# Two transformer layers on one core: attention and routing of each layer as one written-out pipeline over tiles of three images

## The chip, the cores and the metric

The kernel runs on one core of one Trainium2 chip. A core has five engines that run their own instruction queues and meet only at semaphores: TensorE (PE, with its weight loads, PEld), VectorE (DVE), ScalarE (ACT), GpSimd (POOL) and SyncE (SP, which here issues most DMAs). TensorE writes only to PSUM, which has eight banks of 512 fp32 columns. The metric is the time of one execution in microseconds, of which several are taken; smaller is better.

## The reference, cut to what matters

```python
# tokens: 32 images of 3x96x96, patches of 16x16 -> 36 tokens + 1 class token = 37 rows of 256
out = concat([cls, patches @ W.T + b], 1) + pos_enc
# layer 0 and layer 1, each:
x = layernorm(h)                        # over 256, no scale
q, k, v = x @ Wq, x @ Wk, x @ Wv        # 16 heads of 16, causal within an image
q, k = rope(q), rope(k)
h = h + softmax(mask(q @ k.T / 4)) @ v @ Wo   (+ bo in layer 1)
# layer 0: n = layernorm(h); h = n + h; experts see layernorm(n) * gamma + beta,
#          8 experts, the best 2 of a row's router logits
# layer 1: experts and a causal convolution see layernorm(h); 4 experts, skip, zero and relu choices
```

All in fp32. The scheme is read from the kernel and its reference: the residual stream h stays in SBUF for the whole run.

## The kernel before, in words

The 32 images are grouped by threes (G = 3) into NT = 11 tiles of W = 111 rows (the last has two images). The program is a sequence of stages, and each stage is a loop over the 11 tiles with two buffers:

- Tokens (lines 244 to 318): six products (K = 128) per tile, the patches and their weights in the space of the last two experts; VectorE adds position and bias (L293). All engines but TensorE first wait for 16 constant loads (L258).
- Stage A (lines 326 to 483): statistics and norm on VectorE, the root on GpSimd (L406, L410), two transposes (L466), the q, k, v products (L480), copies by ScalarE (L449, L451), rotation on VectorE (L393, L383) and GpSimd (L425) to a scratch area of SBUF.
- Stage B (lines 490 to 615): q and k transposed (L591); the transposed k spread with a head mask over eight heads' blocks by ScalarE, VectorE and GpSimd (L532, L555); the causal mask as a bf16 product (L603), then per image and half a product of all 128 rows with 296 columns (L610); VectorE takes maxima (L574) and subtracts (L579).
- Stage C (lines 618 to 754): Exp (L671), eight transposes (L731), copies (L663, L664), v spread by image on GpSimd (L716), 16 products for 16 heads (L751), reciprocal and scaling (L653, L659).
- Stage D with routing (lines 757 to 831 and `route`, 869 to 1034): the output projection (L828), residual, one or two layer norms, the rows for the experts (L1001 copies them), the router's logits (L1018, copied at L996). `paired` interleaves projection and routing with a lag of five tiles.

Between stages `a_over`, `b_over` and `c_over` wait for the whole of the stage before. Then the choice of experts, the experts (L1528, L1557) and, ahead of layer 1, the fetch of the experts' outputs (L1637), added into h on VectorE (L1654, L1656). The order of the work on each engine is the order in which its queue is written; semaphores only count.

Of the kernel before, what the change touches and what calls it, by code (L numbers as in the profile page):

```python
# [49 lines left out]
SCR = max(SC, H * VW)  # L50
SCALE = DK ** -0.5
EPS = 1e-5
ACT_HEADS = 4


A_COLS = 2 * D + 4 * W + 12 * D
C_COLS = 2 * HH * 128 + 2 * H * VW + 2 * HH * G
B_COLS = A_COLS + 4 * D + 8 * W
WORK = B_COLS + 2 * SC
# [4 lines left out]
def build(nc, patches, tok_w, rows, ident, rope, headmask, imgmask, causal, selq, tri, cumtri,  # L64
          thresholds, iota, pair_tile, padding, wqkv, wo, router, router_bias, gate_up, down,
          gate_up1, down1, conv, out):
# [69 lines left out]
    with ctx:  # L136
# [6 lines left out]
        scr = sb("scr", [128, NT * SCR])  # L143
        v_all = sb("v_all", [W, NT * D])
        wqkv_sb = sb("wqkv_sb", [128, 2, 3 * D])
        wo_sb = sb("wo_sb", [128, 2, D])
        router_sb = sb("router_sb", [128, 2, 2, E])
        rows_sb = sb("rows_sb", [W, 5, D])
        ident_sb = sb("ident_sb", [128, 128])
        rope_sb = sb("rope_sb", [W, 2, DK])  # L150
        headmask_sb = sb("headmask_sb", [128, HH])
        imgmask_sb = sb("imgmask_sb", [W, G + 2])
        causal_f = sb("causal_f", [Q, HH * Q])
        selq_f = sb("selq_f", [Q, 128])
        causal_sb = sb("causal_sb", [Q, HH * Q], bf16)
        selq_sb = sb("selq_sb", [Q, 128], bf16)
        tri_sb = sb("tri_sb", [W, W])
        cumtri_sb = sb("cumtri_sb", [128, E * E])
        thr_sb = sb("thr_sb", [128, MAXT])
        iota_sb = sb("iota_sb", [128, ROWS])  # L160
        pair_tile_sb = sb("pair_tile_sb", [W, NK])
        padding_sb = sb("padding_sb", [128, 2, NS])
        rbias_sb = sb("rbias_sb", [W, E])
        conv_sb = sb("conv_sb", [128, 2, KC + 1])
# [3 lines left out]
        halfneg = sb("halfneg", [W, 1])  # L168
        epsv = sb("epsv", [W, 1])
        spare = sb("spare", [W, 7])  # L170
        stats = [sb(f"stats{s}", [W, 6]) for s in range(2)]
        mv = [sb(f"mv{s}", [W, 2]) for s in range(2)]
        veps = [sb(f"veps{s}", [W, 1]) for s in range(2)]
        rstd = [sb(f"rstd{s}", [W, 1]) for s in range(2)]
        stats2 = [sb(f"stats2{s}", [W, 6]) for s in range(2)]
        mv2 = [sb(f"mv2{s}", [W, 2]) for s in range(2)]
        veps2 = [sb(f"veps2{s}", [W, 1]) for s in range(2)]
        rstd2 = [sb(f"rstd2{s}", [W, 1]) for s in range(2)]
# [24 lines left out]
        consts_in = sem("consts_in")  # L203
# [20 lines left out]
        def part(engine):  # L224

            def add(f):
# [4 lines left out]
        norms_start = []  # L231
        first_rows = []
        project = {}
        V, P, A, T = nc.vector, nc.gpsimd, nc.scalar, nc.tensor


        CONSTS = [(rows_sb[:, :, :], rows), (ident_sb[:, :], ident), (rope_sb[:, :, :], rope),
                  (headmask_sb[:, :], headmask), (imgmask_sb[:, :], imgmask), (causal_f[:, :], causal),
                  (selq_f[:, :], selq), (tri_sb[:, :], tri), (cumtri_sb[:, :], cumtri),
                  (thr_sb[:, :], thresholds), (iota_sb[:, :], iota), (pair_tile_sb[:, :], pair_tile),  # L240
                  (padding_sb[:, :, :], padding), (router_sb[:, :, :, :], router),
                  (rbias_sb[:, :], router_bias), (conv_sb[:, :, :], conv)]

        @part("sync")
        def _(sp):
            half = NF // 2 * D
            sp.dma_start(tokw[:, 0:half], tok_w[:, 0:half]).then_inc(tokw_in[0], 16)

            def load(t, s, k):
                if later(t, 3):  # L250
                    sp.wait_ge(tok_done, t - 2)
                sp.dma_start(patch[s], patches[ds(t, 1), :, :].rearrange("a p n -> (a p) n")).then_inc(patch_in[s], 16)
            load(0, 0, 0)
            sp.dma_start(tokw[:, half:], tok_w[:, half:]).then_inc(tokw_in[1], 16)
            for t in range(1, 3):
                load(t, t, 0)
# [1479 lines left out]
```

## Time and profile before

| what | us |
|---|---|
| median of 3 runs (600.9 to 602.32) | 601.13 |
| the profiled execution | 602.49 |
| its span | 600.7 |
| busy: PE / DVE / POOL / ACT | 505.3 / 333.5 / 315.7 / 232.2 |

The busy time of an engine is the sum over its instructions. The granted TensorE clock is given as a share of the higher of its two levels, so 0.50 is the lower; its mean over the span was 0.903.

### The profile page before, as it was taken

The numbers are of one execution on the slowest core, as the hardware profiler recorded it, in microseconds if no ns is written. First come the engines' busy times: TensorE is split into PE (matmuls) and PEld (weight loads), VectorE is DVE, ScalarE is ACT, GpSimd is POOL, SyncE is SP. The second block draws the span as 40 slices with busy tenths as digits, with TensorE's granted clock in tenths as the row PEclk, the third lists the DMA queues.
The fourth block names the chain that finished last, engine by engine and source line by source line (L and its number), as shares of the span: only waits on it lengthen the run. The fifth ranks groups of instructions, "written<-read, shape, count | busy, mean of one in ns | idle before, by whom it ended". The sixth has DMA issues, their size and how long they took to land.

```text
span 600.7 us, 10978 instructions
## 1 busy us (share of the span) xinstructions
PE 505.3 (84%) x3070; PEld 295.9 (49%) x3071; DVE 333.5 (56%) x897; ACT 232.2 (39%) x515; POOL 315.7 (53%) x517
## 2 busy tenths in 40 slices
PE   6599979989894169999999991867799899789996
PEld 5484434469674123434444440433344897645654
DVE  0136767975777843334334331788799356464533
ACT  0003445745443024333433430323566345654441
POOL 0016976877574023334434411457685477468884
PEclk9799988999955569999999997899799599899999
DMA  4369800000011201111111101240000000000000
GB/s 164 110 232 420 348 1 2 0 1 0 9 35 43 71 27 37 45 35 43 37 43 35 45 26 54 71 148 12 1 1 1 2 0 1 2 0 24 15 23 21
DMA packets 15189, 32.78 MB, mean 55 GB/s; under 512 B 4056, under 2 KB 9159, under 8 KB 14006
## 3 DMA queue, kind: packets, MB, share of 16 engines
q1 hardware_dynamic: 13046, 26.62, 12.6%
q0 software_dynamic: 2112, 5.79, 3.1%
q8 instruction: 14, 0.23, 0.2%
q14 instruction: 17, 0.14, 0.1%
HBM read 27.05 MB, written 5.36 MB: 54 GB/s over the span
## 4 chain that ended last, share of the span: by engine, by line
PE 62%; DVE 12%; issue 8%; POOL 8%; DMA 4%; SPq 3%; ACT 2%; DVEq 1%; POOLq 0%; ACTq 0%
PE psum L1528 19%; PE psum L1557 10%; PE psum L610 6%; PE psum L751 6%; PE psum L315 4%; PE psum L731 4%; PE psum L1537 3%; PE psum L480 3%; SPq L258 2%; DMA scr<-expert_outputs 2%; PE psum L828 2%; PE psum L1518 2%; DVE work L574 2%; POOL rstd L410 2%; DVE work L555 2%
## 5 line engine op out<-in xcount | busy, mean ns | idle before, releaser
L1528 PE MATMUL psum<-w_gu,work 128*64 (+1 forms) x264 | 129.2, 614 | 3.3 <-ACT work L1339 2.1
L1528 PE MATMUL psum<-scr,work 128*64 128x512 f32 x176 | 86.6, 616 | 0.0
L1303 POOL DMA_INDIRECT expert_outputs<-work,dst_u x22 | 34.7, 1576 | 72.0 <-DVE work L1411 72.0
L555 POOL TENSOR_TENSOR work<-work,headmask_sb 128x296 f32<-128x296 f32 x66 | 53.3, 836 | 21.8 <-ACT work L525 21.8
L1557 PE MATMUL psum<-w_dn,work 128*64 (+1 forms) x264 | 63.4, 383 | 0.8 <-ACT work L1364 0.8
L1528 PEld LDWEIGHTS psum<-w_gu,work 128*64 128x64 f32 (+1 forms) x264 | 37.4, 154 | 53.0 <-issue 48.7
L480 PE MATMUL psum<-wqkv_sb,work 128*111 128x512 f32 (+1 forms) x176 | 62.2, 499 | 0.3 <-ACT work L439 0.3
L1364 ACT ACTIVATE work<-psum 128x512 f32<-128x512 f32 (+1 forms) x33 | 19.1, 578 | 101.0 <-PE psum L1537 101.0
L610 PE MATMUL psum<-work 128*37 128x296 f32 x264 | 54.4, 455 | 2.4 <-DVE work L555 2.4
L406 POOL TENSOR_TENSOR veps<-mv,epsv 111x1 f32<-111x1 f32 x22 | 9.6, 435 | 73.8 <-DVE mv L351 73.2
L716 POOL TENSOR_TENSOR work<-v_all,imgmask_sb 111x256 f32<-111x256 f32 x66 | 38.5, 613 | 17.6 <-PE psum L751 17.6
L1557 PEld LDWEIGHTS psum<-w_dn,work 128*64 128x64 f32 (+1 forms) x264 | 37.1, 150 | 17.1 <-issue 4.9
L1450 DVE SCALAR_TENSOR_TENSOR work<-psum,work 128x512 f32<-128x512 f32 x22 | 16.5, 751 | 49.2 <-PE psum L1528 49.2
L315 PE MATMUL psum<-w_gu 128*111 128x256 f32 x132 | 33.1, 418 | 12.1 <-DVE h L293 7.2
L480 PEld LDWEIGHTS psum<-wqkv_sb,work 128*111 128x111 f32 x176 | 30.0, 180 | 26.6 <-issue 23.4
L1557 PE MATMUL psum<-scr,work 128*64 128x256 f32 x176 | 42.6, 385 | 0.0
L425 POOL TENSOR_TENSOR work<-work,rope_sb 111x256 f32<-111x256 f32 x44 | 38.6, 898 | 1.5 <-ACT work L449 1.4
L1297 POOL DMA_INDIRECT work<-expert_inputs,src_u x22 | 22.3, 1012 | 30.7 <-DVE work L1442 23.0
L751 PE MATMUL psum<-work 111*37 111x51 f32 x704 | 35.9, 220 | 0.0
L610 PEld LDWEIGHTS psum<-work 128*37 128x37 f32 x264 | 21.8, 122 | 27.9 <-issue 10.8
L315 PEld LDWEIGHTS psum<-w_gu 128*111 128x111 f32 x132 | 25.8, 197 | 18.7 <-DVE h L293 7.6
L751 PEld LDWEIGHTS psum<-work 111*37 111x37 f32 x704 | 33.0, 122 | 2.2 <-issue 0.4
(176 smaller groups left out, 1020.9 us busy)
## 6 DMA issues: line engine op xcount, KB each, us to landing
w_gu<-gate_up SPq DMA_DIRECT2D x9, 1024.0 KB, 14.0
w_dn<-down SPq DMA_DIRECT2D x9, 512.0 KB, 15.4
w_gu<-patches SPq DMA_DIRECT2D x11, 333.0 KB, 3.0
scr<-expert_outputs SPq DMA_DIRECT2D x10, 222.0 KB
wqkv_sb<-wqkv SPq DMA_DIRECT2D x2, 768.0 KB, 6.0
expert_inputs<-scr SPq DMA_DIRECT2D x11, 111.0 KB
out<-work SPq DMA_DIRECT2D x10, 111.0 KB
w_gu<-tok_w SPq DMA_DIRECT2D x2, 384.0 KB, 3.8
```

What stands on the lines that cost most here:

```text
L315: mm = T.matmul(bank[s][0:W, 0:D], patch[s][:, c * W:(c + 1) * W], tokw[:, c * D:(c + 1) * D], start=c == 0, stop=c == NF - 1)
L425: ins = P.tensor_tensor(o[:, :, a, :], x[:, :, 1 - a, :], sn[:, a, :].unsqueeze(1).broadcast_to([W, 2 * H, DK // 2]), ALU.mult)
L480: mm = T.matmul(b_[s][0:W, 0:w_], xnT[s][:, c * W:(c + 1) * W], wqkv_sb[:, c, o:o + w_], start=c == 0, stop=c == 1)
L555: ins = eng.tensor_tensor(b4[:, b, first:HH, :], k3[:, b, :].unsqueeze(1).broadcast_to([128, n_, Q]), headmask_sb[:, first:HH].unsqueeze(2 ...
L610: mm = T.matmul(sbank(s, b)[f * HALF:f * HALF + Q, 0:HH * Q], qkT[s][:, f * W + b * Q:f * W + (b + 1) * Q], kblk[s][:, k0:k0 + HH * Q], st ...
L716: ins = P.tensor_tensor(v4(s)[:, :, b, 0:DK], v_all[:, ds(t * D, D)].rearrange("p (h d) -> p h d", d=DK), imgmask_sb[:, b:b + 1].unsqueeze ...
L731: mm = T.transpose(tpb(s, j // 4)[0:W, (j % 4) * 128:(j % 4) * 128 + SR], pr[s][:, j * W:(j + 1) * W], ident_sb[0:SR, 0:SR])
L751: mm = T.matmul(ob(s)[f * HALF:f * HALF + Q, hd * VW:(hd + 1) * VW], prT[s][:, p0:p0 + Q], vblk[s][:, v0:v0 + VW], start=True, stop=True)
L1297: pool.indirect_dma_start(xin[s], None, xn_d[:, :], bass.IndirectOffsetOnAxis(src_u[:, i:i + 1], 0)).then_inc(xi[s], 16)
L1303: pool.indirect_dma_start(ys_d[:, :], bass.IndirectOffsetOnAxis(dst_u[:, i:i + 1], 0), yv[s], None).then_inc(ys[s], 16)
L1528: mm = T.matmul(b_[r0:r0 + HR, :], xT[s][:, c * R + r0:c * R + r0 + HR], w_, start=c == 0, stop=c == 1)
L1557: mm = T.matmul(yb[r0:r0 + HR, 0:D], hT[:, c * R + r0:c * R + r0 + HR], w_, start=c == 0, stop=c == 3)
```

## The change: what it does

- Every stage of a layer's attention and routing becomes a function of one tile. For each engine one written-out list of steps calls them: in step i a function works on tile i minus its offset (0 to 10 in layer 0, -2 to 7 in layer 1). The token products and their addition are functions of layer 0's list. There is no wait for a whole stage any more.
- PSUM: one bank for one purpose (tokens, xT and v share bank 0; q, k bank 1; their transposes 2; scores 3 and 4; transposed probabilities 5; outputs and their transposes 6; projection, router rows and logits 7), each with a wait for its last reader.
- Scores: k is masked only for even and odd heads of a pair (`pairmask`), and each product uses 32 rows of the array (one pair of heads), one half of the output rows and 74 columns.
- The norm ahead of attention moves to ScalarE (scale and shift), v's spreading to ScalarE straight from PSUM, the rotation's products to VectorE and its addition to GpSimd; gamma, beta, the bias and the sums of fetched outputs go to GpSimd. Layer 0's second norm is computed from the first one's statistics. There is no scratch area; the routed rows are kept in place.
- Constants: two blocks, `early` and `late`, instead of 16 arrays. Weights and patches alternate on SP's queue. The fetch ahead of layer 1 has four buffers (RING = 4), not one place per tile.

```diff
-            for dst, src in CONSTS:
-                sp.dma_start(dst, src).then_inc(consts_in, 16)
+            sp.dma_start(early_sb[:, :], early).then_inc(early_in, 16)
+            load(1)
             sp.dma_start(wqkv_sb[:, :, :], wqkv[0]).then_inc(attw_in[0], 16)
+            load(2)
             sp.dma_start(wo_sb[:, :, :], wo[0]).then_inc(attw_in[0], 16)
-            for e in range(EARLY):
-                sp.dma_start(w_gu[:, e, :], gate_up[e]).then_inc(experts_in, 16)
-                sp.dma_start(w_dn[:, e, :], down[e]).then_inc(experts_in, 16)
+            sp.dma_start(late_sb[:, :], late).then_inc(late_in, 16)
+            for t in range(3, NT):
+                load(t)
+                e = t - 3
+                if e < EARLY:
+                    sp.dma_start(w_gu[:, e, :], gate_up[e]).then_inc(experts_in, 16)
+                    sp.dma_start(w_dn[:, e, :], down[e]).then_inc(experts_in, 16)
...
+            pool.wait_ge(pool_tables, 3)
+            pool.wait_ge(early_in, 16)
+            pool.wait_ge(late_in, 16)
...
+                def turn_rows(t):
+                    s = t % 2
+                    if t == 0 and L == 0:
+                        pe.wait_ge(early_in, 16)
+                        pe.wait_ge(h_tok, 3)
+                    pe.wait_ge(xnd, of(t))
+                    if t >= 1:
+                        pe.wait_ge(vbd, of(t - 1))
...
+                def queries(t):
+                    if t == 0:
+                        pe.wait_ge(attw_in[L], 32)
+                    if t >= 1:
+                        pe.wait_ge(cod, of(t - 1))
+                        pe.wait_ge(sid, of(t - 1))
+                    project(t, qkb, 0, 2 * D, qkd)
...
+                def scores(t):
+                    s = t % 2
+                    own = lambda a, b: a.rearrange("p (h b k) -> p h b k", h=2, b=G)[:, :, b, :]
+                    pe.wait_ge(qed, of(t))
+                    for j in range(2):
+                        for b in range(G):
+                            for f in range(2):
+                                for n_ in range(2):
+                                    r = slice(32 * (2 * n_ + j), 32 * (2 * n_ + j) + 32)
+                                    o = sbank[n_][f * HALF:f * HALF + Q, j * 2 * W:(j + 1) * 2 * W]
+                                    mm = T.matmul(own(o, b), qT[s][r, f * W + b * Q:f * W + (b + 1) * Q],
+                                                  own(kblk[s][r, f * 2 * W:(f + 1) * 2 * W], b),
+                                                  start=False, stop=True, skip_group_check=True)
+                        if j == 0:
+                            mm.then_inc(half, 1)
+                            pe.wait_ge(half, of(t))
+                    mm.then_inc(scd, 1)
```

TensorE's list of layer 0, and then of layer 1:

```diff
+                if L == 0:
+                    for i in range(NT + LAST):
+                        run(queries, i - 4)
+                        run(turn_rows, i - 3)
+                        run(project_out, i - 6)
+                        run(mask, i - 4)
+                        run(probs0, i - 5)
+                        run(token, i)
+                        run(probs1, i - 5)
+                        run(route_rows, i - 9)
+                        run(turn_qk, i - 4)
+                        run(weigh, i - 5)
+                        run(values, i - 3)
+                        run(scores, i - 4)
+                        run(turn_kept, i - 8)
+                        run(turn_out, i - 5)
+                    return
+                for i in range(NT + LAST1):
+                    run(project_out, i - 5)
+                    run(probs0, i - 4)
+                    run(values, i - 2)
+                    run(probs1, i - 4)
+                    run(turn_qk, i - 3)
+                    run(weigh, i - 4)
+                    run(scores, i - 3)
+                    run(turn_kept, i - 7)
+                    run(turn_out, i - 4)
+                    run(queries, i - 2)
+                    run(route_rows, i - 7)
+                    run(turn_rows, i - 1)
+                    run(mask, i - 2)
```

VectorE's list of layer 0:

```diff
+                if L == 0:
+                    for i in range(NT + LAST):
+                        run_(move, i - 3)
+                        run(residual, i - 7)
+                        run(stat2, i - 7)
+                        run(aggr2, i - 7)
+                        run(token, i - 1)
+                        run_(stat, i - 1)
+                        run(scale, i - 6)
+                        run_(aggr, i - 1)
+                        run_(eps, i - 1)
+                        run(largest, i - 5)
+                        run(subtract, i - 5)
+                        run(eps2, i - 7)
+                        run(rotate, i - 4)
+                        run(norm2, i - 7)
```

GpSimd's list of layer 0:

```diff
+                if L == 0:
+                    for i in range(NT + LAST):
+                        run(gamma, i - 7)
+                        run(root, i - 1)
+                        run(root2, i - 6)
+                        run(rotate, i - 3)
+                        run(beta, i - 7)
+                        run(add_norm, i - 7)
+                    return
```

ScalarE's list of layer 0:

```diff
+                if L == 0:
+                    for i in range(NT + LAST + 1):
+                        run(turned, i - 4)
+                        run(probs0, i - 6)
+                        run(rescale, i - 8)
+                        run(probs1, i - 6)
+                        run(norm, i - 3)
+                        run(logits_out, i - 10)
+                        run(qk_turned, i - 5)
+                        run(values, i - 4)
+                        run(rows_turned, i - 9)
+                        run(out_turned, i - 6)
+                        run(expo, i - 5)
+                    return
```

`LAST` is 10 and `LAST1` 7. In layer 1 the lists of the other engines are of the same kind, with offsets of their own. Choice and experts compute the same as before; the experts' copied weights and the kept rows lie at other places of the work area.

## Rows read from the trace of the kernel before

**Rows 1.** Busy time by stretch: PE, PEld, DVE, ACT, POOL, clock, DMA share, GB/s

```profile
22.00:46.00 24.00, 23.15 (x98) 18.34 (x99) 6.24 (x21) 0.00 (x0) 2.25 (x6) 0.91 0.57 197
46.50:79.60 33.10, 31.65 (x106) 16.46 (x106) 24.38 (x53) 13.40 (x32) 27.23 (x36) 1.00 0.80 329
153.30:191.00 37.70, 30.67 (x137) 24.88 (x137) 29.59 (x121) 16.96 (x51) 25.43 (x55) 0.63 0.10 32
388.00:424.00 36.00, 24.58 (x83) 12.25 (x82) 29.76 (x62) 11.88 (x27) 25.11 (x33) 1.00 0.23 72
467.00:480.00 13.00, 12.45 (x117) 11.71 (x118) 4.23 (x9) 4.62 (x7) 5.73 (x10) 0.50 0.01 2
```

**Rows 2.** The chain that ended last, pieces of it: start, us, what

```profile
22.30 22.99 PE psum L315 x96
...
49.78 2.58 PE psum L480 x8
...
138.67 0.95 PE psum L731 x8
139.62 1.45 PE psum L751 x32
...
191.21 0.19 ACT logits L996
...
236.35 1.72 PE psum L1528 x8
...
503.49 0.87 PE psum L828 x4
...
523.87 0.19 ACT logits L996
```

**Rows 3.** Timeline of TensorE: start, us, engine, line, operation

```profile
99.18 2.22 PE L610 MATMUL psum<-work 128*37 128x296 f32 x12
101.33 0.60 PE L591 MATMUL psum<-ident_sb,work 111*128 111x111 f32 x4
101.86 0.55 PE L603 MATMUL psum<-causal_sb,selq_sb 37*128 37x296 bf16 x3
102.34 2.22 PE L610 MATMUL psum<-work 128*37 128x296 f32 x12
...
508.48 0.35 PE L1027 MATMUL psum<-ident_sb,work 111*128 111x111 f32 x2
508.67 0.47 PE L1018 MATMUL psum<-router_sb,work 128*111 128x8 f32 x4
508.99 0.46 PE L816 MATMUL psum<-ident_sb,work 101*128 101x101 f32 x3
```

**Rows 4.** Groups by line and shape: busy, mean ns of one, idle before

```profile
L425 POOL TENSOR_TENSOR work<-work,rope_sb 111x256 f32<-111x256 f32 x44 | 38.6, 898 | 1.5 <-ACT work L449 1.4
L574 DVE TENSOR_REDUCE work<-psum 101x24 f32<-101x888 f32 x22 | 23.7, 1077 | 7.8 <-PE psum L610 7.7
L579 DVE TENSOR_TENSOR scr<-psum,work 101x296 f32 x48 | 19.4, 460 | 2.4 <-DVE work L574 1.3
L383 DVE TENSOR_TENSOR scr<-work 111x512 f32<-111x512 f32 x12 | 12.0, 996 | 1.2 <-POOL work L425 1.2
L671 ACT ACTIVATE work<-scr 101x888 f32 x12 | 11.2, 937 | 0.0
L439 ACT ACTIVATE work<-psum 128x222 f32<-128x222 f32 x22 | 7.7, 354 | 54.0 <-PE psum L466 54.0
L708 POOL TENSOR_SCALAR work<-ones,imgmask_sb 111x16 f32<-111x16 f32 x12 | 3.7, 342 | 5.1 <-PE psum L610 5.1
```

**Rows 5.** Timeline of the start

```profile
4.96 10.16 PE L315 MATMUL psum<-w_gu 128*111 128x256 f32 x36 [4.96 <-DMA w_gu<-patches]
...
20.72 0.31 DVE L285 CAST causal_sb<-causal_f 37x296 bf16<-37x296 f32 x1 [20.57 <-DMA conv_sb<-conv]
```

**Rows 6.** Timeline of layer 1's start: the second tile's outputs have come

```profile
374.62 0.43 DVE L1654 TENSOR_TENSOR scr<-scr 111x256 f32<-111x256 f32 x1 [1.57 <-DMA scr<-expert_outputs]
```

More of the change, by code:

```diff
@@ L304, in _ @@
-        @part("tensor")
-        def _(pe):
-            pe.wait_ge(tokw_in[0], 16)
-            def product(t, s, k):
-                pe.wait_ge(patch_in[s], 16 * k + 16)
-                if later(t, 3):
-                    pe.wait_ge(h_tok, t - 2)
-                for c in range(NF):
-                    if isinstance(t, int) and t == 0 and c == NF // 2:
-                        pe.wait_ge(tokw_in[1], 16)
-                    mm = T.matmul(bank[s][0:W, 0:D], patch[s][:, c * W:(c + 1) * W],
-                                  tokw[:, c * D:(c + 1) * D], start=c == 0, stop=c == NF - 1)
-                mm.then_inc(tok_done, 1)
-            over(pe, NT, product, unroll=3, head=3)
@@ L321, in attention, with fetched @@
-        def attention(L, h_in, h_out, free_before, make_h=None):
+            act.wait_ge(early_in, 16)
+        got_in = [sem(f"got_in{s}") for s in range(RING)]
+        summed, h_ffn0 = sem("summed"), sem("h_ffn0")
+        def fetched(t):
+            r = WL if t == NT - 1 else W
+            return work[0:r, FETCH_AT + t % RING * 2 * D:FETCH_AT + (t % RING + 1) * 2 * D]
+        def attention(L, h_in, h_out, begin, combine=None):
             base = L * NT
+            of = lambda t: base + t + 1
@@ new lines, in _ @@
+                for t in range(2):
+                    combine(dve, t)
+                first_norms(dve)
+                for i in range(NT + LAST1):
+                    if i + 1 >= 2:
+                        run_(combine, i + 1)
+                    run_(stat, i, 2)
+                    run_(aggr, i, 2)
+                    run(scale, i - 4)
+                    run_(eps, i, 2)
+                    run(largest, i - 3)
+                    run(subtract, i - 3)
+                    run(norm2, i - 5)
+                    run(rotate, i - 2)
+                    run(residual, i - 4)
+                    run(stat2, i - 4)
+                    run(aggr2, i - 4)
+                    run(eps2, i - 4)
+                    run_(move, i, 2)
@@ L1036, in route @@
+            lge, hx, kept = (both_layers[x] for x in ("r_logits_copied", "r_added", "r_rows"))
+            keep_row = lambda t: work[0:W, ROWS_AT + t * D:ROWS_AT + (t + 1) * D]
             step = shared("choice_step")
@@ L1719, in host_arrays @@
     a["conv"] = cv.T.reshape(2, 128, KC + 1).transpose(1, 0, 2)
+    for name, table, n in (("early", EARLY_AT, EARLY_COLS), ("late", LATE_AT, LATE_COLS)):
+        blob = np.zeros((128, n), f)
+        for k, (o, w_) in table.items():
+            v = a.pop(k)
+            blob[:v.shape[0], o:o + w_] = v.reshape(v.shape[0], -1)
+        a[name] = blob
     return {k: np.ascontiguousarray(v) for k, v in a.items()}
```

1164 lines of the change are left out of this document (496 added, 668 removed).

## The prediction

> **What bounds the kernel now.** I read the busy time by stage first, then the chain that ended last, then TensorE's timeline inside two stages, then the lines by form. By stage the reader is to see that the two attention and routing stretches are five stages one after another, with TensorE mostly busy but not always on useful time: from 153.3 to 191 us it is at 0.63 of its clock and from 467 to 480 us at 0.50, the lower of its two levels (1.2 GHz), while 388 to 424 us runs at 1.00 [rows 1]. The chain ends layer 0's routing at 191.21 + 0.19 = 191.4 us and layer 1's at 523.87 + 0.19 = 524.05 us [rows 2]. What lies between (choice, experts) and behind is the same program in both kernels, so the sum is made for these two stretches only.
>
> TensorE's work for one tile at the higher level, from rows: tokens' product 2.6 us (22.99 us for 8 tiles is 2.87, times the clock of that stretch, 0.91); q, k and v 2.58, of which v is a third, 0.86; the two turns of x 0.2 (508.48 to 508.67 for such a pair); a tile of scores with its turns and mask 3.16 (99.18 to the next at 102.34: scores 2.15, turns 0.53, mask 0.48); turning the probabilities and weighing 0.95 + 1.44 = 2.4; output product 0.87 and its three turns 0.3 (eight take 0.95); turns for the router 0.2 and its product 0.33 (508.67 to 508.99 before the next) [rows 2, 3]. That is 12.6 us a tile in layer 0 and 10.0 without the token part in layer 1, so 138 and 110 us for 11 tiles, against 191 and 158 (366.1 to 524.05) us taken. The difference is what the change can reach: start-up, stage borders, the slow clock, and the routing stage, where a chain of VectorE and GpSimd sets 3.4 us a tile for 1.8 us of TensorE.
>
> **The change, part by part.**
>
> Scores. Twelve products of 296 columns become 48 records (24 products, each in two passes) of 74 columns on 32 rows of the array. Same columns in all: 48 x 74 = 12 x 296. At the price per column of q and k (0.43 us for 512 columns, a sixth of 2.58) a record is 0.062 us: 3.0 us if they run one after another, 1.5 if the two column halves overlap as in the experts' products (8 records of 512 columns in 1.72 us, half of 8 x 0.43) [rows 2], 0.75 if the two row groups do so too. The row nearest in shape, the weighing's 32 records of 51 columns in 1.44 us (0.045 each), would give 2.15 if 0.045 is a floor per record. I take 2.15, so no change; ends 0.75 and 3.0. The weighing has its halves in turn now; 0.72 to 1.44, I take 1.44. The Trainium skill, "TensorE: Matmul & The Clock Gate", section "Part 3: Packing small matmuls", has products in different tiles of the array overlap nearly fully; by it both would be near their lower ends. It stands for the faster rival below, and no row here has four groups at once.
>
> Other engines, per tile of layer 0. VectorE: maximum 1.08, subtraction in one instruction about 1.05 (three of 0.46 before), rotation from PSUM 0.7 + 0.85, scaling 0.85, two PSUM additions, one norm and two statistics about 0.43 each, the rest about 1.8: some 8.3 us. ScalarE: Exp 0.93, copies of 222 columns 0.35 each and the larger ones about 0.5, about 7 us. GpSimd about 5 us (one 512-wide addition, 1.5 at twice 0.73 to 0.9 for 256, and four of 256) [rows 4]. It loses the head blocks (2.5 us a tile) and the v blocks (1.84). None reaches 12.6; in layer 1 none reaches 10.
>
> Hand-offs. In one step of layer 1 the chain scores, maximum, subtraction, norm, rotation (VectorE), addition (GpSimd), turns, three ScalarE copies, scores is 2.15 + 1.08 + 1.05 + 0.42 + 1.5 + 1.5 + 0.53 + 1.07 and seven hand-offs of about 0.08, 9.9 us: as long as TensorE's 10.0. So full steps are taken as 10.4. In layer 0 the same chain has 2.6 us of token product beside it, and TensorE sets the step; I add 0.7 us a step for its fourteen waits.
>
> Start. Before, the first addition waits for 16 constant loads until 20.72 us and TensorE stands from 15.1 to 22.3 [rows 5]. Now VectorE needs only the early block, 1.7 MB into the queue. GpSimd waits for the late block, about 4.1 MB in: at 329 GB/s [rows 1] 12.5 us, so about 14.5, then nine small fills of v blocks (0.34 each) before the first root, 18.3. VectorE's move for tile 0 waits for it, ahead of token addition 2 in its queue; TensorE's token 3 waits behind. So three token steps, and step 3 ends at about 23.6 us. Expert weights now stand in the queue between the patches: 1.5 MB is 4.8 us at that rate, under a step of 9 to 12.6 us, so they hide; SP's waits for token t are behind nothing that is late.
>
> Layer 0. Steps 4 to 14 by what stands in them (by tile offset: 2.6; 1.06 at 3; 4.9 at 4; 2.65 at 5; 0.87 at 6; 0.2 at 8; 0.33 at 9): 9.0, 11.2, 12.1, 12.1, 12.3, 12.6, 12.6, 10.0, 10.0, 10.0, and 8.5 up to the last scores: 120.4. With 7 us of waits the last scores end at 151. The tail is one tile alone through maximum, subtraction, Exp (3.1), turns and copies (2.0), weighing, scaling, turns, output (3.8), statistics and root (2.2), GpSimd's gamma, beta and two additions that stand in its queue (3), router (1.2), hand-offs 2 and about 1.5 for queue order: 19, and 4 more since its 4 us of TensorE work will fall to 1.2 GHz. End 174; before 191.4. Gain 17.
>
> Layer 1. The fetches are the same size; tile 1 comes at 374.6 us [rows 6]. Sums on GpSimd instead of VectorE (0.75 for 0.43), two statistics and roots, then a cold TensorE: first scores end at about 392, step 4 starts at 394. Nine steps of 10.4 are 93.6, step 13 up to its scores 6.0, waits 2.5: 496. Tail 14.5 + 3.5 for the clock: 514. Before 524.05. Gain 10. Fetches take 3.1 us a tile there and have 10.4; the layer-1 expert weights go out after the last fetch, about 90 us before use.
>
> Edits priced at nothing: the cast of tri (0.3 us, now just ahead of the choice, on a ScalarE that waits); rows kept in place (saves a ScalarE copy off the path); loops written out (the chain shows pieces of 0.02 to 0.1 us at loop ends; without cover, 2 us in all).
>
> **Sum.** The profiled execution took 602.49 us, span 600.7; 602.5 - 17 - 10 = 575.5. It stood 1.4 above the median of the runs, 601.13, so the median comes to 574.
>
> **Rivals.**
> 1. The array's groups overlap: scores 1.5 or less, weighing 0.8. Per tile -1.3 in layer 0; in layer 1 the chain of hand-offs is shortened only by the scores, -0.6. 14 + 7 = 21: 553. For it: the experts' halves overlap. Against it: 0.045 us a record may be a floor.
> 2. Hand-offs cost more than I count: VectorE and GpSimd slow one another (L383, an addition of 512 elements, takes 1.0 us in half its calls, where the maximum of 888 takes 1.08) [rows 4], and strict queue orders pass each delay on. 1 us more in 10 full steps of layer 0 and 9 of layer 1, 5 in the tails less what is counted: +15 to 20, 591. For it: 9.9 against 10.0 in layer 1.
> 3. Slower: the clock. One bank for each purpose makes TensorE wait between groups; if that holds it at 1.2 GHz, work doubles. Of 248 us of tile work, 27 us at the lower level undo the gain (11%); a fifth makes +50, 624. For it: 0.50 for 13 us of layer 1's weighing although TensorE was busy for 12.45 of them, and 0.63 in the routing stage. Against it: 388 to 424 us ran at 1.00 with TensorE busy for 24.6 of 36 us [rows 1], and the new full steps leave it no gap of that kind. The Trainium skill, same page, section "A second HAM failure mode: psum-queue depth-cycling", says short idle times between groups by cycling PSUM banks make the clock swing; the 388 to 424 row speaks against it here, and by it the case would be this rival.
> 4. The pipeline gives what it costs: fill and drain (some 45 us of thin steps in each layer) eat the overlap. 600, no change.
>
> **Chances.** Forecast 0.53, rival 1 0.16, rival 2 0.17, rival 3 0.11, rival 4 0.03. Within 0.3% (1.8 us) is what a measurement of this kernel can't tell from no change. Faster 0.84, same 0.03, slower 0.13. The forecast's own range is 562 to 585 (terms: waits 0 to 14, tails 5, start 3). The range reaches over rivals 1 and 2: 551 to 600.
>
> **What would show it.** Right: TensorE's first attention product near 20 us; tiles 12.6 to 13.5 us apart in layer 0 and 10 to 11 in layer 1, at a clock of 1.00 from about 35 to 150 us; last logits near 174 us, and 148 us from the first fetch of layer 1 to its last logits (158 before). Wrong: scores far from 2.15 us a tile; steps over 14 us with TensorE waiting for VectorE or GpSimd; 0.50 in the middle; choice or experts of another length.

## The result and the profile after

The changed kernel takes 549.07 us (median of 4 runs, 546.8 to 551.68) against 601.01 us for the kernel before on the same chip: a ratio of 0.9135, 95% interval 0.909 to 0.918. The direction was as predicted, the size was not: 574 us was forecast, and the time lies 2 us below the range. The profiled execution took 549.74 us, its span is 548.0 us. On another chip the changed kernel took 549.01 (0.9119, 0.9098 to 0.9139).

The busy time by stretch of the changed kernel (us of PE, PEld, DVE, ACT, POOL with their counts, then granted clock, DMA share, GB/s):

```profile
20.00:35.00 15.00, 13.51 (x50) 8.75 (x54) 3.78 (x16) 4.09 (x11) 2.32 (x3) 0.80 0.84 325
35.00:140.00 105.00, 99.72 (x1180) 68.92 (x1182) 69.04 (x189) 55.53 (x134) 36.73 (x46) 1.00 0.22 80
140.00:164.00 24.00, 17.31 (x164) 12.88 (x159) 11.22 (x29) 8.05 (x22) 10.80 (x16) 0.61 0.08 25
404.41:440.39 35.98, 34.58 (x468) 24.88 (x469) 25.75 (x77) 21.47 (x57) 13.36 (x17) 1.00 0.01 2
449.00:471.70 22.70, 16.50 (x164) 12.35 (x164) 7.62 (x23) 6.21 (x20) 1.55 (x3) 0.66 0.00 1
```

From 35 to 140 us TensorE is busy for 95% of the time at the higher level, in one stretch, where the kernel before had a routing stage at 0.63 and 13 us at 0.50 [rows 1]. VectorE is busy for 66% there. What is left at a low clock in the two pipelines is their ends, 24 and 23 us, in which one tile after another drains, and their starts.

One full step of layer 0 and one of layer 1, from the chain that ended last (start, us, what):

```profile
62.59 2.60 PE psum L742 x12
...
66.22 1.10 PE psum L850 x28
67.33 1.05 PE psum L763 x4
68.37 0.57 PE psum L811 x24
68.94 0.04 issue
68.99 0.60 PE psum L811 x24
...
69.99 1.73 PE psum L763 x4
...
73.82 2.60 PE psum L742 x12
...
404.41 1.11 PE psum L850 x28
...
413.40 1.10 PE psum L850 x28
```

The token product (L742) begins every 11.23 us, from 62.59 to 73.82, and in layer 1 the weighing (L850) every 8.99 us, with nothing but TensorE and 0.3 us of issue in between. From about 85 us on, with the router's products in it, layer 0's step is 11.48 us. L742 at 2.60, L763 (values 1.05, queries and keys 1.73: 2.78) against 2.58 for the same products in one [rows 2]: these are as priced. The scores (L811) are not: 0.57 + 0.04 + 0.60 = 1.21 us a tile, where I had 2.15, and neither is the weighing: 1.10, where I had 1.44.

Where the last logits (L699) are written, in the timeline of ScalarE, one of each layer:

```profile
163.63 0.18 ACT L699 ACTIVATE logits<-psum 111x8 f32<-111x8 f32 x1 [1.00 <-PE psum L894]
471.47 0.18 ACT L699 ACTIVATE logits<-psum 111x8 f32<-111x8 f32 x1 [1.00 <-PE psum L894]
```

Layer 0's routing ends at 163.8 us (191.4 before), layer 1's 133.3 us after its first fetch is issued at 338.34 (158.0 before) [rows 2]: 27.6 and 24.7 of the 52.7 us between the two profiled executions. Choice and experts of layer 0, 163.8 to the issue at 338.34, kept their length within 0.5 us.

### The profile page after: what moved, and what is told of

It reads as the page before. It is cut to its first block, busy times and chain, and to the rows that moved or that the text cites. A ratio compares the mean times of both kernels' runs of the same rounds, so it can differ in the third digit from the quotient of the medians.

```text
span 548.0 us, 11226 instructions
## 1 busy us (share of the span) xinstructions
PE 465.6 (85%) x3840; PEld 274.6 (50%) x3841; DVE 277.6 (51%) x805; ACT 220.1 (40%) x482; POOL 208.9 (38%) x335
## 4 chain that ended last, share of the span: by engine, by line
PE 74%; DVE 8%; issue 7%; DMA 4%; POOL 3%; ACT 3%; SPq 1%; DVEq 0%; POOLq 0%; ACTq 0%
PE psum L1461 21%; PE psum L1490 11%; PE psum L763 9%; PE psum L811 5%; PE psum L742 4%; PE psum L850 4%; PE psum L1470 3%; PE psum L822 3%; PE psum L871 3%; PE psum L1451 2%; PE psum L894 2%; DMA late_sb<-late 2%; PE psum L798 2%; DMA work<-expert_outputs 2%; PE psum L788 2%
## 5 line engine op out<-in xcount | busy, mean ns | idle before, releaser
L1461 PE MATMUL psum<-work 128*64 128x512 f32 x176 | 86.5, 616 | 0.0
L763 PE MATMUL psum<-wqkv_sb,work 128*111 128x256 f32 (+1 forms) x176 | 68.8, 518 | 1.2 <-issue 0.6
L560 POOL TENSOR_TENSOR work<-work 111x512 f32<-111x512 f32 x22 | 29.0, 1316 | 68.4 <-DVE work L424 41.7
L1490 PE MATMUL psum<-work 128*64 128x256 f32 x176 | 42.6, 385 | 0.0
L742 PE MATMUL psum<-w_gu 128*111 128x256 f32 x132 | 35.0, 421 | 6.8 <-DMA w_gu<-patches 4.9
L664 ACT ACTIVATE work<-psum 111x404 f32<-111x404 f32 x44 | 22.5, 512 | 42.6 <-PE psum L822 42.6
L763 PEld LDWEIGHTS psum<-wqkv_sb,work 128*111 128x111 f32 x176 | 28.7, 182 | 17.4 <-issue 13.7
L1350 DVE COPY work<-w_gu 128x2048 f32 x22 | 28.2, 1285 | 13.4 <-issue 13.4
L637 ACT ACTIVATE work<-psum,early_sb 111x256 f32<-111x256 f32 x66 | 26.6, 482 | 17.0 <-PE psum L763 17.0
L432 DVE TENSOR_REDUCE work<-psum 101x24 f32<-101x888 f32 x22 | 23.8, 1083 | 18.9 <-PE psum L811 18.9
L822 PE MATMUL psum<-early_sb,work 101*111 101x101 f32 x176 | 26.9, 278 | 6.3 <-ACT work L664 4.2
L742 PEld LDWEIGHTS psum<-w_gu 128*111 128x111 f32 x132 | 25.1, 198 | 13.8 <-DMA w_gu<-patches 5.6
L822 PEld LDWEIGHTS psum<-early_sb,work 101*111 101x111 f32 x176 | 22.9, 184 | 15.3 <-ACT work L664 5.5
```

The lines of the kernel that those rows point to most:

```text
L432: V.tensor_reduce(mx[s], s4, AX.X, ALU.max).then_inc(mxd, 1)
L560: P.tensor_tensor(cosd[s], cosd[s], sind[s], ALU.add).then_inc(rad, 1)
L637: ins = A.activation(v4(t)[:, :, b, 0:DK], heads(xb[0:W, 0:D]), ACT.Copy, scale=imgmask_sb[:, b:b + 1])
L664: A.activation(n3(prT[s][:, j * 512:(j + 1) * 512]), n3(ptb[0:W, :]), ACT.Copy).then_inc(done, 1)
L742: mm = T.matmul(xb[0:W, 0:D], patch[s][:, c * W:(c + 1) * W], tokw[:, c * D:(c + 1) * D], start=c == 0, stop=c == NF - 1)
L763: mm = T.matmul(b_[0:W, 0:w_], xnT[s][:, c * W:(c + 1) * W], wqkv_sb[:, c, o:o + w_], start=c == 0, stop=c == 1)
```

## The experiments

**The two product orders.** A record is one pass of a product in the trace; a float32 product has two. In the changed kernel the 24 products (48 records) of a tile's scores go round the two halves of the array's columns (f) and two groups of its rows (n_), so that no product follows one in its own group; the weighing's 16 (32 records) go from column half to column half. First both orders were undone:

```
-                        for b in range(G):
-                            for f in range(2):
-                                for n_ in range(2):
+                        for n_ in range(2):
+                            for f in range(2):
+                                for b in range(G):
...
-                    for hd in range(HH):
-                        for f in range(2):
+                    for f in range(2):
+                        for hd in range(HH):
```

> The changed kernel, with the order of the score products within a pair of heads changed to bank, half, image (so six records in a row use the same part of the array), and the weighing's 16 products one half after the other as before the change. Theory 1 (products on different parts of the array run side by side when they come in turn, and TensorE sets the steps): scores go from 1.21 to 2.2 to 3.0 us a tile, weighing from 1.11 to 1.44, so 22 x 1.3 to 2.1: 29 to 46 us more, 578 to 595, and steps of layer 0 from 11.23 to 12.6 to 13.3. Theory 2 (what I mis-sized is the waits; the products are cheap in any order): under 5 us more, 549 to 554.

586.36 us (585.04 to 587.83), 0.9769 of the kernel before, 0.9716 to 0.9821: 37 us slower than the changed kernel. Then only one of the two kinds of turn was left in the scores, the column halves (order n_, b, f) or the row groups (order f, b, n_):

> The changed kernel with the score products in the order bank, image, half: only the two column halves of the array come in turn, not the two row groups. Theory 1: between 1.21 and the serial figure; 1.5 us a tile if halves overlap fully and nothing else does, so about 6 us more in all. If the floor is per record (0.025 us) it stays 1.21.

> The changed kernel with the score products in the order half, image, bank: only the two row groups come in turn, and the halves one after the other. Theory 1: about 1.5 us a tile if the row groups overlap fully, about 6 us more in all; 2.2 or more if only column halves overlap.

556.62 and 555.51 us, one run each. The chains of the three, same pieces:

```profile
108.02 1.02 PE psum L811 x22
109.08 1.08 PE psum L811 x22
```

above the scores of one tile with neither turn; with the column halves alone:

```profile
103.94 0.71 PE psum L811 x24
104.69 0.76 PE psum L811 x24
```

So a tile's scores take 2.14 us with no turn (x22 because a few records are missing), 1.51 with either one, 1.21 with both (the row groups alone show the same 0.71 and 0.76). The price I took, 2.15, is that of the order with no turn.

But that order isn't one without overlap, and 2.15 is no price per record. The starts of the single records in these traces show it. A tile's scores are two blocks of 24 records, a record lasts 0.22 us, and the second block waits for the end of the first. From the first start of a block to its last it is 0.86 us with no turn, 0.54 with either one and 0.375 with both. At the price per column (0.062 us a record) the 24 would take 1.49 us one after another, and a quarter of that is 0.37. So with four groups in turn the starts do come four times as close; the rest of the 1.21 us is mainly twice the length of a last record, one for each block. With no turn the starts are 0.064 to 0.097 us apart at the two ends of a block, as the price per column has it or more; between them they are 0.006 to 0.057 apart, so groups ran side by side there too. The kernel before has the same: its 12 score records of 296 columns start 0.249 us apart at the end of a tile, which would make 2.99 us for 12, and take 2.15 [rows 3]. The weighing before, with starts 0.042 us apart for 51 columns, is at the price per column (0.043) and hardly overlaps. The Trainium skill, "TensorE: Matmul & The Clock Gate", section "Part 3: Packing small matmuls", has such groups overlap nearly fully. These starts agree with it, for two kinds of turn together as well.

The weighing alone put back:

> The changed kernel with the weighing's products one half after the other again (the scores keep the new order). Theory 1 (TensorE alone sets the steps and the two new product orders are both gains): the weighing goes from 1.11 to the 1.64 us a tile that it had with both orders undone, a full step of layer 0 from 11.48 to about 12.0, the program from 549 to about 561 (22 tiles by 0.53). Rival (the two orders are tied, so that the one is worth nothing without the other): 549 to 552 here, the 37 us of the earlier run coming from the scores alone. The prediction's own price (a record of the weighing at 0.045 us, 1.44 a tile) would give 556.

563.9 us (one run; some 15 more). In its chain the weighing reads:

```profile
66.70 1.64 PE psum L850 x31
```

That is 0.54 us a tile more than the 1.10, 12 us over 22 tiles, and not the 0.33 that my 1.44 would give: the serial price was itself too low, because half of the new weighing's records have a weight of 64 columns where the kernel before has 37 (111x64 against 111x37 in the rows of L850 and L751). Scores and weighing together: (0.93 + 0.54) x 22 = 32 of the 37 us measured; where the other 5 lie isn't shown. The rival that one is worth nothing without the other falls.

**The weighing's order alone, in the kernel before.**

> The kernel before, with only the order of the weighing's products changed: head by head, the two halves in turn. Theory 1: 1.44 falls to about 1.1 us a tile and stage C, where TensorE was busy all the time, falls from 2.38 to about 2.05 us a tile: 22 x 0.33, 7 us less, about 594. Theory 2, or if the copies of VectorE and ScalarE then set stage C: 0 to 2 us less.

609.04 us, ratio 1.0142 (1.0087 to 1.0197): 8.5 us slower, where 7 less were expected. The busy time of its weighing stages in both layers:

```profile
126.00:153.00 27.00, 27.00 (x337) 24.46 (x337) 11.96 (x25) 11.24 (x17) 14.43 (x25) 0.50 0.00 1
480.00:503.00 23.00, 23.00 (x290) 20.93 (x288) 10.12 (x21) 8.76 (x15) 12.28 (x21) 0.50 0.00 0
```

TensorE is busy for all of it, and the clock stays at its lower level, where the kernel before had 1.00 from 126 to 153 us. A tile takes 1.75 for the turns and 1.51 for the weighing instead of 0.95 and 1.45 [rows 2]. The fall itself isn't the new order's doing: in layer 0 the clock is at 0.50 from 124.8 us on. TensorE had stood for 2.7 us between the scores and this stage, the first turns had just begun (L731), and the first reordered product (L751) was still to come:

```profile
124.72 1.69 PE psum L731 x8
126.41 1.51 PE psum L751 x32
```

The kernel before has such a pause in both layers; its profile shows no fall in layer 0 and one in layer 1. What the order changes is the way back. In layer 1 both kernels begin the stage at 0.50. The one before does three tiles so, with 2.55 us for a weighing, and then has 1.00:

```profile
477.92 2.55 PE psum L751 x32
481.42 1.44 PE psum L751 x32
```

It is at 0.99 from 480 to 503 us; this one stays at 0.50 for the whole stage. Two products of the mask's kind in each tile of the stage were to bring the clock back:

```
+                    for _ in range(2):
+                        T.matmul(bank[6][:, 0:HH * Q], selq_sb[:, :], causal_sb[:, :],
+                                 start=True, stop=True, skip_group_check=True)
```

> The kernel before with the weighing's products in the order of the changed kernel, as in the earlier run that took 609, and in addition two products of the mask's kind (bfloat16, 128 rows by 296 columns, into a bank that nobody reads) in every tile of that stage. Theory 1 (the order itself is a gain there too, and only the granted clock of 0.50 in that stage ate it): with the denser products the clock is at 1.00 through most of the stage, a tile takes 2.1 to 2.4 us instead of 3.26, and the program is at 594 to 601. Rival (another thing, such as GpSimd's rows of values or the weight loads, holds the stage at its 3.26 us a tile): the stage stays at 3.2 or longer, 608 to 614.

625.03 us (619.65 to 627.59), a miss: the clock is 0.50 still, and the products (0.60 us for the two) simply add to each tile's 3.26. With three products of the identity by itself instead (float32, all 128 rows by 128 columns):

> The kernel before with the weighing's products in the changed order (609 us alone, the stage at a clock of 0.50) and three identity products (float32, 128 by 128) added to each tile of that stage, where two mask products had left the clock at 0.50. Theory 1 (the clock was all that ate the gain): clock 1.00 in the stage, a tile at 0.95 + 0.4 + 1.1 = 2.4 us, the program at 599 to 603, level with the kernel before. Rival (the clock does not rise, or the stage is held by something else): a tile at 3.6 to 4.1, 616 to 628.

598.59 us (596.33 to 601.97), ratio 0.9968, interval 0.9939 to 0.9996. Its chain, from the second tile of the stage to the third, and the stage's busy time:

```profile
129.42 1.49 PE psum L731 x8
130.92 0.69 PE psum L743 x6
131.61 0.87 PE psum L754 x32
132.48 0.95 PE psum L731 x8
...
480.00:503.00 23.00, 22.09 (x345) 19.53 (x345) 13.21 (x38) 11.74 (x25) 14.23 (x26) 1.00 0.00 0
```

The clock rises and stays at 1.00, and the 32 weighing records (L754 there) take 0.87 us in the new order against 1.45: the order is a gain of 0.58 us a tile in this kernel too, which the added 0.69 spends again. With the clock at 1.00 the loss of 8 us is gone, so it was the clock's. In layer 0 the clock falls here too, in the same pause, and is back at 130.5 us. Beside it stands the Trainium skill, same page, section "Part 1: The HAM clock gate": activity releases the throttle. Busy time as the profile counts it doesn't bear that out here: the engine's share was 100% at 0.50 and 96% at 1.00, and what told the cases apart was which products it was busy with, and in which order. Why the small records bring the clock back when they run one half after the other and not when they overlap, these runs don't say. In the changed kernel overlapping records like these stand between larger products, and the clock is 1.00 from 35 to 140 us.

**What else sets a step.** VectorE's product by the cosines done twice:

```
+                    dve.wait_ge(again_done, base + t)
+                    V.tensor_tensor(heads(again[:, :]), heads(qkb[0:W, 0:2 * D]),
+                                    rope_sb[:, 0, :].unsqueeze(1).broadcast_to([W, 2 * H, DK]),
+                                    ALU.mult).then_inc(again_done, 1)
```

> The changed kernel with VectorE's product by the cosines done twice (0.69 us more for VectorE in every step, between a tile's queries and keys and its rotation; the second goes to a tile of its own and the outputs stay). Theory 1 (TensorE is the bound of every step, with slack on the chain through VectorE): steps stay at 11.48 and 9.0 us, the program gains at most one or two such products where each layer's pipeline fills, 549 to 552. Rival (the chain of hand-offs between the engines is level with TensorE, as the prediction had it at 9.9 us a step of layer 1): the 0.69 us goes into most steps, +10 to +17, 559 to 566.

557.46 us (553.18 to 557.99), between the two; the profiled execution is the fastest, 553.18. In its chain the full steps are as they were, 62.41 to 73.63 and, by the scores of layer 1, 408.52 to 417.52:

```profile
62.41 2.60 PE psum L748 x12
73.63 2.60 PE psum L748 x12
...
102.99 0.64 PE psum L817 x24
103.65 1.09 DVE work L438
...
107.34 0.66 DVE work L430 x2
...
109.53 0.34 DVE h L464
110.01 0.53 PE psum L900 x4
...
115.28 0.64 PE psum L817 x24
```

But from 103 us on, when the last token product is done and a step of layer 0 is 2.6 us shorter for TensorE, the chain goes through VectorE: the scores, their maximum (L438), the two instructions on the subtraction and norm, rotation, the addition to the residual (L464), for which the router's product (L900) waits, and behind that in TensorE's queue stand turns, weighing, values and the next scores. The changed kernel has the same chain in the first two of these steps, 103.17 to 113.25 and on to 123.34: 10.1 us for 9.25 of TensorE; the two after them, 9.72 and 8.61 us, are mostly TensorE's. With the product twice the four take 12.29 (at a clock of 0.86), 10.70, 9.92 and 9.00. So a full step of layer 0 (11.48 us with the router) has 1.4 us to spare over this chain, twice the 0.69 added, and the late steps have nearly nothing. The three slower runs (557 to 558) were not profiled; their mean clock is 0.908 to 0.911 against 0.916, which fits more such falls and doesn't show them.

The token products and additions of layer 0 put back ahead of the steps as their own loop; the expert weights then stand behind all patches in SP's queue, and the first step waits for all tokens:

```
-                        run(token, i)
...
+                    for t in range(NT):
+                        token(t)
```

> The changed kernel with the tokens' products and additions of layer 0 put back ahead of the steps as a loop of their own, as in the kernel before; attention and routing stay one pipeline of steps, and the product orders stay. Theory 1 (the steps are all TensorE's, so a product moved out of them makes them shorter by its own time and costs it again outside): steps of layer 0 at 8.9 instead of 11.5 us, 11 tiles by 2.6 us back in front, in which the patches' transfers and the low clock make the loop some 3 to 8 us longer: 552 to 558, layer 1 as it is. Rival (the token products fill holes that the steps of layer 0 have anyway): steps at 10.5 or more, 565 to 575.

560.75 us (555.87 to 564.92), ratio 0.9331 (0.9255 to 0.9407), between the two. Theory 1 had the loop right and the steps wrong:

```profile
4.98 30.92 PE psum L740 x132
...
102.73 0.57 PE psum L809 x24
...
109.26 0.34 DVE h L457
109.74 0.53 PE psum L891 x4
...
112.81 0.57 PE psum L809 x24
```

The loop takes 30.9 us, and a step with the router in it is then 10.08 us long, held by the same chain through VectorE and the residual, not 8.9. So the token product costs such a step 1.4 us of its 2.6: the rest fills a wait. With layer 0 ending at 173.7 instead of 163.8 us, having the token products inside the steps is worth 10 us there; a part of it is the clock, 0.66 from 41 to 62 us in this run, where the changed kernel has 1.00.

**Start and end.** GpSimd's wait for the late block and its nine fills moved behind the first roots, and an early activation of one element:

```
-            pool.wait_ge(late_in, 16)
+            A.activation(first_act[:, :], ident_sb[0:1, 0:1], ACT.Identity)
...
+                        if i == 7:
+                            pool.wait_ge(late_in, 16)
...
+                        if i == 3:
+                            fills()
```

> The changed kernel with the start of both pipelines taken apart: GpSimd no longer waits for the late block nor fills the columns of ones ahead of its first variance root (the wait stands at the eighth step, the nine fills behind the first roots), and a one-element activation at the start makes ScalarE load its table early. Theory 1 (the 6 us that layer 0 started later than predicted are this chain, late block 14.4, fills 2.7, table 1.3 us, and the low clock that its hole brings): layer 0's steps begin 2 to 5 us sooner, layer 1's up to 2.7 us, 543 to 548 for the program. Rival (the early steps wait for the patches' and weights' transfers anyway): within 2 us of the changed kernel beside it, whose later fills then cost 1 us or so in a step.

545.32 us (545.02 to 547.74) against 549.01 for the control beside it, 0.9073 of before (0.9045 to 0.9102).

> The changed kernel itself once more, as the control of the three runs beside it. Theory 1: 547 to 552, steps of 11.2 to 11.5 and 8.5 to 9.0 us as in its first profile. Rival (the first profile flattered it): 553 or more.

The start of the changed kernel in the chain that ended last:

```profile
4.63 9.80 DMA late_sb<-late
14.62 2.74 POOL work L593 x9
17.36 0.53 POOL rstd L543
18.16 1.28 ACT L622
21.34 5.12 PE psum L742 x12
27.02 2.80 PE psum L763 x8
30.55 2.83 PE psum L742 x12
```

The late block lands at 14.43 and the root stands at 17.36, as predicted (14.5; 18.3 for the end of the root). What I had not counted is behind them: a table load of ScalarE (L622, 1.28 us) and, since TensorE stood from 16.6 to 20.2 us, the lower clock (0.50 from 20 to 26 us), at which the fourth token product takes 5.12. In the experiment, where the wait and the fills are gone (its first lines are token products too):

```profile
14.20 2.81 PE psum L750 x12
18.50 2.81 PE psum L750 x12
25.41 2.83 PE psum L750 x12
```

These are the third to the fifth token product. The fourth takes 2.81 instead of 5.12, and the fifth starts at 25.41 instead of 30.55. Of these 5 us, 3.7 reach the end of the program.

Layer 1's turning and routing of a tile one step sooner (offset 6 for 7), the first of two edits at the ends:

```
-                    run(turn_kept, i - 7)
+                    run(turn_kept, i - 6)
```

> The changed kernel with layer 1's turning and routing of a tile one step earlier (offset 6 instead of 7 in TensorE's, ScalarE's order). Theory 1 (the end of layer 1 is a serial line of router products at 2.3 us a tile at the lower clock, so one tile fewer of them behind the last projection is one such round less): 2.0 to 2.5 us faster than the changed kernel beside it. Rival (the earlier products stand in front of the last attention steps and wait for the residual there): no gain, or up to 2 us slower.

548.1 us (547.74 to 548.23): 0.9 less than the control, not the 2.0 to 2.5 expected. One round of the router less stands behind the last projection, but the clock of 449 to 472 us fell to 0.61 from 0.70 in the control.

Products of the identity by itself in the last steps of both pipelines, 20 and 18 spread over the first of them and 4 at the end of each:

```
+                def warm(n):
+                    for _ in range(2 * n):
+                        T.matmul(sbank[0][:, 0:128], ident_sb[:, :], ident_sb[:, :],
+                                 start=True, stop=True, skip_group_check=True)
```

> The changed kernel with products of the identity by itself (float32, 128 rows by 128 columns, into a bank of scores that is read no more) put into the last steps of both pipelines, 20 in the step after the last scores and 4 in each later one, where TensorE waits for VectorE, ScalarE and GpSimd. Theory 1 (the last 20 us of each layer's pipeline run at a granted clock of 0.61 to 0.66 because TensorE falls idle there, and would be shorter at the full one): clock near 1.0 there, 3 us a layer gained, 543 to 547. Rival (as with the mask products in the kernel before: more TensorE work does not bring the clock back in this kind of stage, and the added products only stand in the way): clock as low as before and 2 to 6 us more, 551 to 556.

546.11 us (545.7 to 546.43), 2.9 less than the control. Busy time of the same two stretches as above:

```profile
140.00:164.00 24.00, 18.69 (x214) 16.64 (x212) 13.61 (x47) 7.14 (x21) 9.95 (x15) 1.00 0.08 24
449.00:471.70 22.70, 19.66 (x157) 15.78 (x158) 8.08 (x45) 9.46 (x24) 2.07 (x4) 1.00 0.00 1
```

The clock is at 1.00 in both (0.61 and 0.66 above). Layer 0's last logits come 1.4 us and layer 1's 4.3 us before the control's. The added products stand in the chain themselves, 0.9 us at a time.

**All three together**, and then with 2 instead of 4 identity products at the end of each step:

> The changed kernel with the three edits together: the start taken apart, layer 1's routing one step earlier, and the identity products in the last steps. Theory 1 (the three terms are separate places of the program): the gains of 3.7, 0.9 and 2.9 us add up to 7.5, 541 to 542.5. Rival (they share a place: the earlier routing leaves a hole that the added products fill, or the earlier start only moves a wait): 543.5 to 546.

> The same with two instead of four identity products in each of the last steps but the first. Theory 1 (of the 0.9 to 1.1 us that each such group takes in the chain of the last steps, half is saved, and the clock stays at 1.00): 2 to 4 us less than with four, 538 to 541. Rival (two are not enough and the clock falls to 0.50 in the last steps again): as with four or slower, 542 to 546.

543.91 us (541.97 to 545.87), 0.9051 of before (0.9012 to 0.909), 5 us below the control where the three alone add up to 7.5; and 540.33 us (median of 6 runs, 538.35 to 546.35), 0.9015 (0.8967 to 0.9063). In the timeline of ScalarE its last logits:

```profile
158.79 0.18 ACT L707 ACTIVATE logits<-psum 111x8 f32<-111x8 f32 x1 [1.10 <-PE psum L906]
462.27 0.18 ACT L707 ACTIVATE logits<-psum 111x8 f32<-111x8 f32 x1 [0.64 <-PE psum L906]
```

Layer 0 ends 4.8 us and layer 1 9.2 us before the changed kernel's. It is the fastest version run, some 9 us below the changed kernel by the medians, and its interval lies below that of the control. That the clock stays at 1.00 held for layer 1 only (0.97 from 445 to 465 us); layer 0 ran at 0.83 from 140 to 160 us, 0.50 in the last five of them, where four products a step had 1.00, and was shorter all the same.

## Why the prediction was wrong

By the landmarks of the two profiled executions, in the prediction's own parts:

| part | predicted | measured | difference |
|---|---|---|---|
| layer 0: to the end of step 3 | 23.6 | 28.1 | +4.5 |
| from there to the last scores | 127.4 | 114.2 | -13.2 |
| last scores to last logits | 23 | 21.5 | -1.5 |
| layer 1: first fetch to first scores | 25.9 | 24.9 | -1.0 |
| first to last scores | 104 | 88.2 | -15.8 |
| last scores to last logits | 18 | 20.3 | +2.3 |
| sum | | | -24.7 |

The rest up to 549.74 against 575.5, 1 us, is choice, experts and the tail behind.

- **Scores and weighing**: the step that failed. I had bounded the scores between 0.75 and 3.0 us and took 2.15, by the row of the weighing, 0.045 us a record "if 0.045 is a floor per record". It was no floor: it is what 51 columns cost one after another (0.043). Measured were 1.21 us in the new order and 2.14 in the old. That the old order gives just my number is luck, since it is 3.0 less a partial overlap, and the 2.15 of the kernel before [rows 3] is so too. The weighing: 1.10, where I took its present 1.44 for an unchanged size and overlooked the wider weights (1.64 in the old order). My sum is 0.94 + 0.34 = 1.28 us a tile too long, 28 us over 22 tiles, a little more than the whole miss. The experts' row in which 8 records of 512 columns take half their time [rows 2] was the nearer one by what matters, the halves in turn; I chose by the size of the record.
- **The rest of the sum** was not exact either. With both orders undone the kernel takes 586.36 us, 12 above the forecast. Of these 4.4 are the weighing's wider weights (0.20 x 22) and 6.8 the start of layer 0 and the end of layer 1 in the table. So the 25 us that were missed are 37 of overlap less 12 by which other terms were too short.
- **Waits in full steps**: 0.7 us a step allowed in layer 0 and 0.4 in layer 1. Measured: 1.06 us in which TensorE stood in the three steps from 51.37 to 85.24, 0.35 a step, and 0.31 of issue in a step of layer 1. Right in kind, twice too much in layer 0.
- **Hand-offs**: the chain of 9.9 us in layer 1 was to be level with TensorE. It was not: TensorE alone gave 9.0, and a VectorE made 0.7 us slower left that as it was. The chain exists, but in two of layer 0's late steps, where it takes 10.08; there I had 10.0 for TensorE's own work and so the right number from the wrong cause. That layer 1 has the same 10-us chain spread over more than one step is how I read the 9.0; it isn't shown.
- **Start**: the late block, the fills and the root came as predicted. The table load (1.28 us) and the clock behind the hole (5.12 for 2.81) were left out; they are most of the 4.5 us. The experiment on the start took the counted waits away with them, so it doesn't price the two by themselves.
- **Ends**: at a clock of 0.61 and 0.66, as allowed for. With it held at 1.00 the layers won 1.4 and 2.9 us net of the added products; the 4 and 3.5 that I put down for it are not tested closer than that. Layer 1's end was still 2.3 us longer than counted; in its chain the router's rounds stand one after another, 2.32 us each.
- **Rival 1** (overlap) was the right mechanism and had 0.16. Its price was too small in layer 1, where I let the hand-offs stand in the way, so 553 and not 549. **Rival 3** (the clock) did not come: 1.00 from 35 to 140. But what I had for it, a stage of small products that stays at 0.50 while TensorE is busy, is real: in the kernel before with the new weighing order it cost 8 us.

## What to carry to other kernels

Before pricing small products by a row of similar ones, work out what their columns cost one after another, and compare the row with it: a row below that price overlaps already. Then look in which order the products go over the array's column halves and row groups. Here the starts of records came twice as close with two groups in turn (0.042 to 0.024 us in the weighing) and four times with four. When products are moved into a step as fillers, price them by the wait that the step's longest chain through the other engines leaves (it took in 1.2 of the token product's 2.6 us here), and look at what the steps without them become. Where TensorE falls idle in the drain of a pipeline, a few full-size products can pay for themselves through the clock, if they are few.

## What was not expected of the hardware

- TensorE busy for 27.00 of 27.00 us and its clock at 0.50 all the while, in small overlapping float32 records. The clock had fallen ahead of them, at the end of a pause. Two bfloat16 products of 37 rows in each tile didn't bring it back, three float32 products over the whole array brought it to 1.00 in the second tile; in the order of one half after the other the stage's own records had it back after three tiles.
- Records in different groups of the array start as little as 0.002 to 0.008 us apart. Blocks of 24 records (74 columns, 32 rows, four groups in turn) start within 0.375 us, 0.016 each; 32 records of 51 columns (37-column weights, two halves in turn) within 0.73, 0.024 each, and within 0.88, 0.028 each, when half of the weights are 64 columns wide. No floor was met in these; what doesn't shrink is the 0.22 us of the last record, paid wherever something waits for a block.
